# First stage of a fused attention and feed-forward layer: normalized tiles transposed by TensorE alone, with four PSUM banks, evictions shared between two engines, and a second group projected in halves

**Profile.** The page is one execution under the profiler, slowest core; times in us unless marked ns, Lnnn a source line. Parts: engine busy times, 40 slices in busy tenths (PEclk is TensorE's granted clock), DMA queues, the critical chain, the costliest instruction groups (busy, mean ns, idle before and its releaser), DMA issues.

```text
span 5098.9 us, 88551 instructions; the slowest of 8 cores (4978.2 to 5098.9 us)
## 1 busy us (share of the span) xinstructions
PE 4628.6 (91%) x33665; PEld 2639.6 (52%) x34304; DVE 1186.4 (23%) x2279; ACT 2610.4 (51%) x2481; POOL 184.7 (4%) x272
## 2 busy tenths in 40 slices
PE   5868565499999999999998999999999999999998
PEld 3424222144455555555555666666666666666544
DVE  5513232121233333333323000012000030000120
ACT  3211111100144444444458888888888888888600
POOL 0000000000000000000000000000000000000011
PEclk8989777799999999999999999999999999999999
DMA  8886999933555555555547777874444554444555
GB/s 220 152 109 79 137 137 116 91 70 75 122 129 123 130 123 132 124 130 122 133 99 200 155 180 156 175 204 118 118 114 116 117 171 117 110 125 109 174 148 134
DMA packets 553764, 674.91 MB, mean 132 GB/s; under 512 B 250699, under 2 KB 441163, under 8 KB 529355
## 3 DMA queue, kind: packets, MB, share of 16 engines
q1 hardware_dynamic: 498205, 466.74, 40.6%
q0 software_dynamic: 38592, 146.82, 19.3%
q10 hardware_dynamic: 16560, 55.66, 4.6%
HBM read 596.74 MB, written 131.09 MB: 143 GB/s over the span
## 4 chain that ended last, share of the span: by engine, by line
PE 80%; SPq 10%; DMA 5%; issue 2%; ACT 2%; DVE 2%; ACTq 0%; DVEq 0%; POOL 0%; POOLq 0%
PE pO L414 18%; PE pF L374 17%; PE st L397 16%; PE pF L475 16%; PE st L358 10%; SPq L946 9%; DMA XT<-xn 2%; DMA xh<-x_full 1%; ACT PT L602 1%; SPq L934 1%; DVE stat L665 1%; DMA xp<-x_full 1%; PE pF L482 1%; DMA x1c<-out 1%; ACT xn L616 1%
## 5 line engine op out<-in xcount | busy, mean ns | idle before, releaser
L602 ACT ACTIVATE PT<-st,shift_b 128x1024 bf16<-128x1024 f32 x2048 | 2261.9, 1113 | 879.2 <-PE st L397 878.8
L414 PEld LDWEIGHTS pO<-vb,PT 128*128 128x128 bf16 x16384 | 1091.0, 98 | 511.0 <-issue 51.2
L414 PE MATMUL pO<-vb,PT 128*128 128x129 bf16 x16384 | 1262.4, 220 | 12.2 <-DVE xs L819 0.9
L397 PE MATMUL st<-qb,kb 128*128 128x512 bf16 x3906 | 1177.9, 379 | 32.4 <-ACT PT L602 12.9
L358 PE MATMUL st<-XT,Wq 128*128 128x512 bf16 x3605 | 832.4, 392 | 318.7 <-ACT osv L562 185.9
L475 PE MATMUL pF<-Wf,xn2T 128*128 128x512 bf16 x3890 | 1086.6, 379 | 9.7 <-DVE fo L828 2.5
L374 PE MATMUL pF<-XT,Wq 128*128 128x512 bf16 x3938 | 1002.2, 379 | 8.3
L358 PEld LDWEIGHTS st<-XT,Wq 128*128 128x128 bf16 x3680 | 367.8, 100 | 781.3 <-issue 375.0
L475 PEld LDWEIGHTS pF<-Wf,xn2T 128*128 128x128 bf16 x4096 | 392.0, 98 | 443.5 <-issue 7.3
L374 PEld LDWEIGHTS pF<-XT,Wq 128*128 128x128 bf16 x4096 | 380.4, 98 | 366.7
L828 DVE COPY fo<-pF 128x512 f32<-128x512 f32 x128 | 88.4, 691 | 1697.4 <-PE pF L482 1697.4
(11 more groups left out here) (63 smaller groups left out, 1273.7 us busy)
## 6 DMA issues: line engine op xcount, KB each, us to landing
Wf<-wfb_d SPq DMA_DIRECT2D x192, 512.0 KB, 5.5
xh<-x_full ACTq DMA_DIRECT2D x45, 1024.0 KB, 16.8
Wq<-wq POOLq DMA_DIRECT2D x32, 1024.0 KB, 8.3
xs<-x_full SPq DMA_DIRECT2D x128, 256.0 KB, 4.1
out<-xs SPq DMA_DIRECT2D x128, 256.0 KB, 4.0
Wf<-wff POOLq DMA_DIRECT2D x64, 512.0 KB, 9.0
x1c<-out SPq DMA_DIRECT2D x16, 2048.0 KB, 11.0
wfb_d<-Wf SPq DMA_DIRECT2D x8, 4096.0 KB, 18.1
```

Source lines behind the costliest of these rows:

```text
L397: mm = t.matmul(st[p % 2][:, c * 512:(c + 1) * 512], keys[:, (2 * p + c) * 128:(2 * p + c + 1) * 128], qb[u % 2][:], start=True, stop=True)
L414: mm = t.matmul(pOt[b][:, 0:129], PT[G % NPT][:, c * 512 + b * 128:c * 512 + b * 128 + 128], vb[kk % 2][:, 2 * p + c, 0:129], start=(p == ...
L602: s.activation(PT[G % NPT][:], st[p % 2][:], AF.Exp, scale=1.0 / math.sqrt(128.0), bias=shift_b[:, 0:1]).then_inc(s_exp, 1)
```

**Starting point.**

| | value |
|---|---|
| three timed runs | 5078.75, 5151.4, 5717.26 us (median 5151.4) |
| profiled execution | 5100.52 us |
| span of the profiled core (the slowest of 8) | 5098.9 us |
| spans of the 8 cores | 4978.2 to 5098.9 us |
| TensorE busy over the span | 4628.6 us, 91% |
| VectorE, ScalarE busy | 1186.4 us, 2610.4 us |
| chain of waits, share of the span: TensorE, SyncE's DMA queue, DMA | 80%, 10%, 5% |

**Reference program.**

```python
def _layernorm(x, axis=-1, eps=1e-5):
    m = jnp.mean(x, axis=axis, keepdims=True)
    v = jnp.var(x, axis=axis, keepdims=True)
    return (x - m) / jnp.sqrt(v + eps)
...
    B, S, E = x.shape                                   # 4, 4096, 4096
    xq = (x @ wq + bq).reshape(B, S, H, D)              # 32 heads of 128
    xk = (x @ wk + bk).reshape(B, S, KV, D)             # 8 key/value heads
    xv = (x @ wv + bv).reshape(B, S, KV, D)
    q = _rope(xq, cos, sin)
    k = _rope(xk, cos, sin)
    ...
    probs = jax.nn.softmax(scores.astype(jnp.float32), axis=-1)
    out = jnp.einsum('bhqk,bkhd->bqhd', probs, v).reshape(B, S, E)
...
x = x + _L0_attn_ref(_layernorm(x, axis=-1), L0_attn_wq, ...)
x = x + _L0_ffn_ref(_layernorm(x, axis=-1), L0_ffn_gate, ...)
```

**Change tried.** Every half is now transposed by TensorE; the transposing DMAs and their semaphores are gone. The transposes of groups 2 to 7 stand inside the items of `TURN`, one set of eight after matmuls 4, 12, 20 and 28 of an item. They go through four PSUM banks instead of two (the two of `pF` and the two of `pO`, both unused in this stage). In the first two groups ScalarE copies every second bank and VectorE the others (`filled` waits for the right one); in the later groups VectorE copies all. The second group is projected in two halves of 256 tokens: the first half of its four items is issued once its first two tiles are in, the second half after the other two. VectorE's order within the first two groups and the place of a few loads and stores of SyncE change with it.

```diff
--- before.py
+++ after.py
@@ -34,7 +34,6 @@
 FMM = 33
 VP = 130
 VS = 144
-KP = 24
 NFG = 32
 
 
@@ -45,9 +44,8 @@
 NI = len(ITEMS)
 STATS_AT = {5: 8, 8: 9, 10: 10, 12: 11, 14: 12, 17: 13, 19: 14, 22: 15, 41: 16, 44: 17, 47: 18, 49: 19,
             51: 20, 54: 21, 56: 22, 59: 23, 61: 24, 64: 25, 66: 26, 69: 27, 71: 28, 74: 29, 76: 30, 79: 31}
-TURN_PE = {7: (16, 17), 9: (18,), 10: (19,), 12: (20, 21), 14: (22, 23)}
-TURN_DMA = {15: 12, 18: 13, 20: 14, 23: 15, 44: 16, 45: 17, 48: 18, 50: 19,
-            52: 20, 55: 21, 57: 22, 60: 23, 63: 24, 65: 25, 67: 26, 70: 27, 73: 28, 75: 29, 77: 30, 80: 31}
+TURN = {7: 8, 10: 9, 12: 10, 14: 11, 16: 12, 19: 13, 21: 14, 24: 15, 44: 16, 46: 17, 49: 18, 51: 19,
+        53: 20, 56: 21, 58: 22, 61: 23, 63: 24, 66: 25, 68: 26, 71: 27, 73: 28, 76: 29, 78: 30, 81: 31}
 TABK_AT = {8: 2, 18: 3, 46: 4, 52: 5, 66: 6, 74: 7}
 
 
@@ -231,7 +229,8 @@
     pO = nc.alloc_psum_tensor("pO", [128, 1024], F32)
     pF = [nc.alloc_psum_tensor(f"pF{i}", [128, 512], F32) for i in range(2)]
     psA = [st[i // 2][:, 512 * (i % 2):512 * (i % 2) + 512] for i in range(4)]
-    psT = [pF[0][:].bitcast(BF16), pF[1][:].bitcast(BF16)]
+    psT = [pF[0][:].bitcast(BF16), pF[1][:].bitcast(BF16),
+           pO[:, 0:512].bitcast(BF16), pO[:, 512:1024].bitcast(BF16)]
     pOt = [pO[:, 512 * (t // 2) + VP * (t % 2):512 * (t // 2) + VP * (t % 2) + VP] for t in range(4)]
     pOs = pO[:].rearrange("p (b r) -> p b r", r=512)[:, :, 128:128 + VP + 1:VP]
 
@@ -248,8 +247,7 @@
     s_id, s_cb = sem("id"), sem("cb")
     s_x = [sem(f"xl{i}") for i in range(7)]
     s_bs, s_st, s_ln, s_r, s_nm, s_app = (sem(n) for n in ("bs", "stt", "ln", "r", "nm", "app"))
-    s_tp, s_te = sem("tp"), sem("te")
-    s_xt = [sem(f"xt{i}") for i in range(3)]
+    s_tp, s_te, s_ta = sem("tp"), sem("te"), sem("ta")
     s_wx = [sem(f"wx{i}") for i in range(4)]
     s_ws = [sem(f"ws{i}") for i in range(2)]
     s_wl = [sem(f"wl{i}") for i in range(3)]
@@ -306,10 +304,6 @@
             return Wl[l - 40], s_wl[l - 40], 16
         return Wq[1], s_ws[1], 16 * 19
 
-    def turned_by_dma(eng, k):
-
-        eng.wait_ge(s_xt[k % 3], 16 * ((k - KP) // 3 + 1))
-
     def key_stored(eng, r):
 
         eng.wait_ge(s_os[r % 3], 16 * (r // 3 + 1))
@@ -317,6 +311,12 @@
     def value_stored(eng, r):
 
         eng.wait_ge(s_ov[r % 3], 16 * (r // 3 + 1))
+
+    def filled(eng, i):
+
+        if i >= 1:
+            eng.wait_ge(s_ta, min(16, (i + 1) // 2))
+        eng.wait_ge(s_te, i // 2 + 1 if i < 32 else i - 15)
 
     def pe_transposes(t, k, b):
 
@@ -325,41 +325,53 @@
             t.wait_ge(s_app, k + 1)
         if i == 0:
             t.wait_ge(s_id, 16)
-        if i >= 2:
-            t.wait_ge(s_te, i - 1)
+        if i >= 4:
+            filled(t, i - 4)
         for c in range(8):
             e = 8 * b + c
-            tr = t.transpose(psT[i % 2][:, c * 128:(c + 1) * 128], xn[k % 3][:, e * 128:(e + 1) * 128], idb[:])
+            tr = t.transpose(psT[i % 4][:, c * 128:(c + 1) * 128], xn[k % 3][:, e * 128:(e + 1) * 128], idb[:])
         tr.then_inc(s_tp, 1)
 
     def pe_stage_a(t):
         for n in range(NI):
             l, g = ITEMS[n]
             W, landed, count = weights(l)
-            if n in (0, 4):
-                for k in range(2 * n, 2 * n + 8):
+            if n == 0:
+                for k in range(8):
+                    for b in (0, 1):
+                        pe_transposes(t, k, b)
+            if n == 4:
+                for k in range(8, 12):
+                    for b in (0, 1):
+                        pe_transposes(t, k, b)
+                filled(t, 23)
+                for m in range(4, 8):
+                    if is_key(m - 4):
+                        t.wait_ge(s_kt, 4 * ordinal(m - 4) + 3)
+                    else:
+                        t.wait_ge(s_ve, ordinal(m - 4) + 1)
+                    for e in range(EC):
+                        t.matmul(psA[m % 4][:, 0:256], Wx[m - 4][:, e, :], XT[1][:, e, 0:256],
+                                 start=(e == 0), stop=(e == EC - 1))
+                for k in range(12, 16):
                     for b in (0, 1):
                         pe_transposes(t, k, b)
             if n in (0, 1, 2, 3) or (l >= 4 and ITEMS[n - 1][0] != l):
                 t.wait_ge(landed, count)
             if (l, g) == (JOIN[g], g) and g >= 1:
-                if 8 * g + 7 < KP:
-                    t.wait_ge(s_te, 16 * g + 16)
-                else:
-                    for k in range(8 * g + 5, 8 * g + 8):
-                        turned_by_dma(t, k)
+                filled(t, 16 * g + 15)
             if n >= 4 and is_key(n - 4):
                 t.wait_ge(s_kt, 4 * ordinal(n - 4) + 3)
             elif n >= 4:
                 t.wait_ge(s_ve, ordinal(n - 4) + 1)
+            lo = 256 if 4 <= n < 8 else 0
             for e in range(EC):
                 if n == 0 and e % 8 == 0:
-                    t.wait_ge(s_te, 12 + e // 8 + 1)
-                mm = t.matmul(psA[n % 4], W[:, e, :], XT[g % 4][:, e, :], start=(e == 0), stop=(e == EC - 1))
-                if e == 16 and n in TURN_PE:
-                    for k in TURN_PE[n]:
-                        for b in (0, 1):
-                            pe_transposes(t, k, b)
+                    filled(t, 12 + e // 8)
+                mm = t.matmul(psA[n % 4][:, lo:512], W[:, e, :], XT[g % 4][:, e, lo:512],
+                              start=(e == 0), stop=(e == EC - 1))
+                if e % 8 == 4 and n in TURN:
+                    pe_transposes(t, 2 * TURN[n] + e // 16, (e // 8) % 2)
             mm.then_inc(s_it, 1)
 
     def pe_q(t, i):
@@ -543,15 +555,20 @@
         for k in (2 * j, 2 * j + 1):
             buf, landed, count = xhalf(k)
             s.wait_ge(landed, count)
-            if 3 <= k < KP + 3:
+            if k >= 3:
                 s.wait_ge(s_tp, 2 * (k - 2))
-            elif k >= KP + 3:
-                turned_by_dma(s, k - 3)
             s.activation(xn[k % 3][:], buf[:], AF.Identity,
                          bias=nm[j % 2][:, 0:1], scale=rr[j % 2][:, 0:1]).then_inc(s_app, 1)
             if 16 <= k < 61:
                 s.wait_ge(s_app, k + 1)
                 xload(s, k + 3)
+
+    def act_tevict(s, i):
+        g = i // 16
+        e = 8 * (i % 4)
+        s.wait_ge(s_tp, i + 1)
+        s.activation(XT[g][:, e:e + 8, ((i // 4) % 4) * 128:((i // 4) % 4) * 128 + 128],
+                     psT[i % 4].rearrange("p (c t) -> p c t", t=128), AF.Identity).then_inc(s_ta, 1)
 
     def act_value(s, n):
         r = ordinal(n)
@@ -574,13 +591,16 @@
         for j in range(4):
             act_rsqrt(s, j)
             act_apply(s, j)
+            act_tevict(s, 4 * j + 1)
+            act_tevict(s, 4 * j + 3)
         s.wait_ge(s_cb, 32)
         act_value(s, 1)
+        act_value(s, 3)
         for j in range(4, 8):
             act_rsqrt(s, j)
             act_apply(s, j)
-            if j == 4:
-                act_value(s, 3)
+            act_tevict(s, 4 * j + 1)
+            act_tevict(s, 4 * j + 3)
         for n in range(5, NI + 1):
             if not is_key(n - 1):
                 act_value(s, n - 1)
@@ -656,15 +676,21 @@
             act_ax(s, 12 + c)
 
 
+    def dve_stats_half(v, j, half):
+        buf, landed, count = xhalf(2 * j + half)
+        v.wait_ge(landed, count)
+        for c in range(4):
+            bs = v.bn_stats(stat[j % 2][:, (4 * half + c) * 6:(4 * half + c + 1) * 6],
+                            buf[:, c * 512:(c + 1) * 512])
+        if half == 1:
+            bs.then_inc(s_bs, 1)
+
     def dve_stats(v, j):
-        for half in (0, 1):
-            k = 2 * j + half
-            buf, landed, count = xhalf(k)
-            v.wait_ge(landed, count)
-            for c in range(4):
-                bs = v.bn_stats(stat[j % 2][:, (4 * half + c) * 6:(4 * half + c + 1) * 6],
-                                buf[:, c * 512:(c + 1) * 512])
-        bs.then_inc(s_bs, 1)
+        dve_stats_half(v, j, 0)
+        dve_stats_half(v, j, 1)
+        dve_aggr(v, j)
+
+    def dve_aggr(v, j):
         v.wait_ge(s_bs, j + 1)
         if j >= 2:
             v.wait_ge(s_ln, j - 1)
@@ -681,8 +707,10 @@
         j, half = divmod(k, 2)
         g, tc = divmod(j, 4)
         v.wait_ge(s_tp, i + 1)
-        v.tensor_copy(XT[g][:, 16 * half + 8 * b:16 * half + 8 * b + 8, tc * 128:tc * 128 + 128],
-                      psT[i % 2].rearrange("p (c t) -> p c t", t=128)).then_inc(s_te, 1)
+        if k % 8 == 0 and b == 0 and g >= 3:
+            v.wait_ge(s_it, 8 if g == 3 else last_of_group(g - 4) + 1)
+        v.tensor_copy(XT[g % 4][:, 16 * half + 8 * b:16 * half + 8 * b + 8, tc * 128:tc * 128 + 128],
+                      psT[i % 4].rearrange("p (c t) -> p c t", t=128)).then_inc(s_te, 1)
 
     def dve_krope(v, n):
         r = ordinal(n)
@@ -747,41 +775,32 @@
     def dve_stage_a(v):
         v.memset(eps_b[:], EPS)
         v.memset(shift_b[:], -C_SHIFT).then_inc(s_eps, 1)
-        for j in range(4):
```

(65 more changed lines are left out.)

**Effect.** Faster: a run takes 5.2% less time than it did.

The kernel became faster: the ratio of its time to the time before is 0.948, 95% interval 0.942 to 0.953. The profiled execution took 4819.75 us, against 5100.52 us before. In two more executions of the changed kernel the cores of one die ran at a granted clock of 0.85 and 0.84 and they took 5473.74 and 5547.87 us; the ratio leaves such slow executions of either kernel out.

A forecast was written before the change was run, and what follows sets the result against it. TensorE was taken to bound the first stage only where no tile is turned, waits elsewhere; 51 us start, 902 items, about 89 transposes and 70 waits end it near 1112 us, 225 earlier, so 5100 becomes 4870 us, range 4800 to 4960.

The forecast's parts named there:

- ScalarE, held by the transposing DMAs, was where the wait came from: First stage: matmuls wait 318.7 us, 185.9 us ending with ScalarE's value evictions, late because ScalarE waits 312.9 us for `xn`.
- the DMA engines were full, and would be relieved: First stage: most waiting falls where DMA engines are full; removing all transposing DMAs removes their load there.
- The sum: First stage: 51 us start, 902 us items, about 89 us transposes, 70 us waits; ends near 1112 instead of 1337 us.
- Items: First stage: its 4096 matmuls on TensorE at 0.220 us each, 902 us.
- Transposes: First stage: about 89 us of added TensorE transposes behind the first matmul, priced from 38.0 us for 384.
- Waits that stay: First stage: 70 us over 24 tiles and the first groups, from x loads at 16.8 us each and a 23 us period.
- the halves bring the first items forward by 10 us: Second group, first stage: halving it brings its first items forward some 10 us, as its tiles are still arriving.
- the second stage stays as it is: Second stage, whose first matmul started at 1337.5 us: unchanged by the change.
- The strongest way to the other side: First stage: x loads stay slow, ScalarE still holds value evictions, transposes come on top; gain below 100 us, 5020 us.

**Why the prediction was right.**

The prediction was 4870 us, in a range of 4800 to 4960, from 5100; the profiled execution took 4820 us and the ratio is 0.948 (0.942 to 0.953). Point by point:

**The main cause.** The measured outcome comes mainly from the transposing DMAs of groups 3 to 7 that are gone. With them alone put back into the changed kernel, the profiled execution took 5047.8 us, and the second stage started at 1239.9 us (mean of the cores) instead of 1039.7 us: 200 of the 247 us by which the first stage shrank. With the order of the first two groups put back instead, the time was 4818.2 us, as without it. The other 47 us were not isolated. Some 20 us of the whole go with the clock: TensorE waited less and was granted 1.00 instead of 0.79 from 450 to 750 us, and on the slowest cores its streamed matmuls were busy for 810.9 us instead of 832.4 us.

**That ScalarE, held by the transposing DMAs, was where the wait came from: borne out as a wait, not settled as a mechanism.** ScalarE waited 312.9 us for these DMAs before, and 30.2 us for anything ahead of its normalizations after; the streamed matmuls waited 318.7 us and now none. With the DMAs back ScalarE waited 323.4 us. But with a plain copy of the same size from memory to memory issued in the same place, for which ScalarE waits in the same way, it was held only 60.5 us, and the second stage's start moved by 7 us. So the order alone doesn't do it. The plain copy landed in 4.9 us at best, 18.4 us by the median and 34.4 us at worst. A transposing DMA of 0.5 MB landed in 4.4 us at best, 26.9 us by the median and 77.3 us at worst:

```profile
L946 SPq DMA_TRANSPOSE XT<-xn x40: 1850/12192/36371, 207.6 to 1024.6; - x40
...
DMA to landing us min/median/max: 4.4/26.9/77.3
```

(duration of the issue on SyncE, min, median and max in ns, then of the landing; the kernel before). With the transposing DMAs put back, the packets of SyncE's queue took a DMA engine 83 ns each on the mean, and with the plain copies 23 ns, though by the median a packet of 256 bytes took 18 ns in both. The mean is made by few: from 450 to 750 us single packets of 256 bytes lasted up to 6.8 us (1.4 us with plain copies), and 8 KB packets of ScalarE's queue, which loads x, up to 17.7 us (2.1 us). What stops them is not shown. The page "Advanced Engine Details and Errata" of the Trainium skill, section "X-Bar Transpose (TRN2)", says that transpose DMAs are as fast as regular ones; at their best they were so here (4.4 us against 4.9 us), beside loads of x and weights they were not. The page "VectorE: DVE Perf Modes" of the Trainium skill, section "The three transpose paths", puts the DMA's 128 x 128 block at 1309 ns and TensorE's at 390 ns; here a half is 16 such blocks, so the median landing is 1.7 us a block and the best 0.28 us, and TensorE gives 55 ns of its time for one in a row of eight. The order of the two paths agrees.

**What the prediction left out: SyncE.** It is held while it issues a DMA, and issues one after another. The chain that ended last, 200 to 1225 us in the kernel before:

```profile
by line: SPq L946 42.9%; PE st L358 31.8%; DMA XT<-xn 9.3%; DMA xh<-x_full 5.8%; SPq L934 3.3%; SPq L929 1.9%; issue 1.2%; DVE stat L665 0.8%; SPq L935 0.8%; ACT xn L550 0.8%; ACT osv L562 0.2%; DVE t2K L697 0.1%; DVE t2K L699 0.1%; DVE t1K
```

`SPq L946`, the issue of the transposing DMAs, is the largest part of it on this core, 43%, and 18 to 55% by core; the landing of these DMAs is 9%. The 40 issues held SyncE for 611 us on this core. In the changed kernel they are gone. Over the runs, the second stage starts later (mean of the cores) the longer SyncE is held by these issues (slowest core): 1075.9 us for 233 us with one plain copy in each place, 1157.2 us for 446 us with two, 1239.9 us for 564 us with the transposing DMAs put back, 1432.5 us for 814 us with four plain copies. With ScalarE held by the plain copies as well it starts 7 and 31 us later, at 166 and 780 us on SyncE. An issue of a transposing DMA took 1.9 us at best and 12.2 us by the median, so most of the time in it is itself a wait, for what is not shown. No run changed the time on SyncE alone: that it costs most of the 200 us is likely, and not shown.

**That the DMA engines were full, and would be relieved: right, and larger than the sum had it.** In 450 to 750 us their share fell from 1.14 to 0.59, and over the whole span the loads of x landed in 7.4 us instead of 16.8 us. But the loads of x by their median do not explain the 200 us: with the transposing DMAs put back they landed in 12.5 us over the whole span, with one plain copy in each place in 15.0 us, and that cost only 36 us. Their longest differ, 70.9 us against 27.8 us. With the transposing DMAs back, TensorE itself waited 99 us for weights, 90.5 us for evictions of values, 63.4 us for those of keys and 21.0 us for a transposing DMA (slowest core). How the 200 us divide between slow loads, the long hold of `xn` and the issues on SyncE stays open. With two or four times the plain traffic the key stores were caught behind it on SyncE, which was not so before (VectorE waited 208.6 and 547.1 us for them, against 10.2 us). A transposing DMA that nothing waits for wasn't tried.

**The sum.** It put the stage's end at 1112 us; it ended at 1042 us on the profiled core. Three terms were too large.

- Items: 0.220 us a matmul, 902 us. The chain's pieces of before counted 49 where 50 matmuls had passed, as some records are missing (3605 of the 3680 streamed matmuls are there); after, 72 take 15.54 us, 0.216 us each, 885 us for 4096.
- Transposes: 0.099 us each, 89 us, from 38.0 us for 384. That group had run in part at a lowered clock and between waits. Between matmuls at the full clock a set of eight moves the next matmul by 0.44 us (from 560.41 to 560.85 us in the first lines below), 0.055 us each: the 96 sets inside items cost 42 us.
- Waits that stay: 70 us, worked out with loads of x at the 16.8 us of before. TensorE waits 43 us after its first matmul, 25 us of it in the first two groups. The load time was itself a consequence of the DMAs that went away, and should have been lowered with them.

With a start at 51.6 us the measured terms make 1022 us. Most of the other 20 us lie before 150 us, where 16 more sets of eight stand outside the items and the granted clock was 0.84 (50 to 100 us) and 0.87 (100 to 150 us); they were not separated.

TensorE in the changed kernel, 560 to 576 us:

```profile
560.41 0.61 PE L332 MATMUL pF<-idb,xn 128*128 128x128 bf16 x8
560.85 1.89 PE L371 MATMUL st<-XT,Wq 128*128 128x512 bf16 x8
562.58 0.61 PE L332 MATMUL pO<-idb,xn 128*128 128x128 bf16 x8
...
575.29 0.61 PE L332 MATMUL pF<-idb,xn 128*128 128x128 bf16 x8 [1.30 <-ACT xn L560]
```

Its waits from 150 us to the end of the stage, all of them:

```profile
PE pF L332 <- ACT xn L560: 18.2, 12, 2.6
```

**That the halves bring the first items forward by 10 us: missed.** The first halves did start earlier (99.1 us against 113.8 us), but the shorter second halves ran into the normalization of tile 8, and the streamed items started at 150.0 us instead of 144.0 us (core 0). Putting tile 8's transposes one item later brought them to 142.5 us on that core. The stage then ended 8 to 11 us earlier on four cores and 5 to 8 us later on the other four, 1038.6 us against 1039.7 us on the mean. From 150 us to the end of the stage TensorE waits only 18.2 us in all, so there is little left to win.

**That the second stage stays as it is: nearly.** It took 8 us longer on the mean of the cores; no run looked for the cause.

**The strongest way to the other side** (loads of x stay slow, ScalarE keeps holding the evictions, gain under 100 us) did not come: both of its conditions hung on the DMAs that the change removes.

**What to carry to other kernels.**

A DMA transpose was paid here beyond its own landing: look at the share of the DMA engines, at the longest landings of the other loads and not only their median, and at how long the engine that issues it is held. If TensorE idles there, turn the tiles on TensorE between matmuls; eight blocks cost it 0.44 us here. When a change relieves a shared queue, price the waits that stay with the relieved times, not with those of the trace before. Look along the chain of waits for the issuing queue too: the one wait that a prediction explains (here ScalarE's) can be the end of a line that starts there.

**What the runs showed of the hardware that I had not expected.**

A packet of 256 bytes took a DMA engine 18 ns by the median, both when it transposed within SBUF and when it copied memory to memory, in the same place of the same kernel; but the means of their queues were 83 and 23 ns, as beside the transposing DMAs single packets, of other queues too, lasted up to 17.7 us. One transposing DMA of 0.5 MB held the engine that issued it for 12.2 us by the median and up to 36.4 us. And a DMA that nothing waits for can still stop a kernel by its issue: four copies of 0.5 MB in place of each transposing DMA held the key stores behind them on SyncE's queue and cost 393 us (1432.5 us less 1039.7 us), while the DMA engines' share from 450 to 750 us was only 0.76:

```profile
450.00:750.00 300.00, 179.66 (x963) 86.74 (x960) 93.90 (x152) 41.76 (x42) 4.22 (x8) 0.80 0.76 164
```
